# Expert tiles of 256 rows with a turned second product, and the shared expert's second product turned, ahead of the tiles

### Which function is being tuned?

```python
D, H, E, TOPK = (128, 512, 8, 2)            # T = 8 * 256 = 2048 tokens
x = x + xattn(layernorm(x), ctx, ctx, ...)
normed = hidden * rsqrt(var + 1e-08) * norm_weight      # hidden = layernorm(x)
shared = maximum(normed @ sw1 + sb1, 0.0) @ sw2 + sb2
probs = sigmoid(flat @ router_w.T)
scores, idx = top_k(probs, TOPK)
w = scores / (sum(scores, -1) + 1e-06)
h = maximum(einsum('td,edh->teh', flat, ew1) + eb1[None], 0.0)
eo = einsum('teh,eho->teo', h, ew2) + eb2[None]
routed = einsum('teo,te->to', eo, comb)     # comb: w at the two chosen experts
x = x + shared + routed
```

### Which lines change?

An expert tile has 256 rows (`TW`), and the list has 23 tiles. Its two halves are turned one after the other, and both products have 256 moving columns. The second product is turned: weights stationary, hidden values moving, so that its result has the outputs on partitions. VectorE adds the bias there, TensorE turns it back in two halves, ScalarE scales it, and GpSimd scatters each half. VectorE copies both weights of a tile's expert, 1,024 columns, to `w12`. The shared expert's second product is turned alike (512 moving columns) and turned back by `back`; its bias is added by ScalarE, and all four chunks come ahead of the tiles or among the first three. Blank runs and ends are 256 rows long. TensorE no longer reads the expert of a tile.

```diff
-    R = T + P
+    TW = 2 * P
+    R = T + TW
...
-    SLT = TOPK * T // P + E - 1
+    SLT = TOPK * T // TW + E - 1
...
-    XG = 10
+    XG = 8
     YW = 4
-    ZT = E + E
+    ZE = 2 * E
+    ZT = ZE + 2 * (E - 1)
     NCOL = HB + 3
...
-    xs_d = nc.dram_tensor("sorted_scratch", (E * R + E * P, ROW), F32, kind="Internal").ap()
+    xs_d = nc.dram_tensor("sorted_scratch", (E * R + (E - 1) * TW, ROW), F32, kind="Internal").ap()
...
-        LATE = SH - HB
-        SUM_BANK = [4, 5, 4, 7]
+        SUM_BANK = [4, 5, 4, 6]
...
-                r = sp.value_load(starti[0:1, i:i + 1], min_val=0, max_val=E * R + (E - 1) * P)
+                r = sp.value_load(starti[0:1, i:i + 1], min_val=0, max_val=E * R + (E - 2) * TW)
                 if i >= XG:
-                    sp.wait_ge(scattered[(i - XG) % YW], 16 * ((i - XG) // YW + 1))
-                nc.sync.dma_start(xg[i % XG][:], xs_d[bass.ds(r, P), :]).then_inc(xg_in[i % XG], 16)
+                    sp.wait_ge(scattered[(i - XG) % YW], 32 * ((i - XG) // YW + 1))
...
-                pool.wait_ge(ty_out, t + 1)
-                gp.indirect_dma_start(eo_d, bass.IndirectOffsetOnAxis(xg[t % XG][:, DST:DST + 1].bitcast(U32), 0),
-                                      ysw[t % YW][:], None).then_inc(scattered[t % YW], 16)
+                for s in range(2):
+                    pool.wait_ge(ty_out, 2 * t + s + 1)
+                    gp.indirect_dma_start(eo_d, bass.IndirectOffsetOnAxis(xg[t % XG][:, s, DST:DST + 1].bitcast(U32), 0),
+                                          ysw[t % YW][:, s, :], None).then_inc(scattered[t % YW], 16)
...
+            def turned_sum(c):
+
+                act.wait_ge(rest_in, 16 * 7)
+                act.wait_ge(down_done, HB * (c + 1))
+                wait(act, back_full, c)
+                a.activation(shT[:], ps[:, SUM_BANK[c], :], ACT.Identity, bias=sb2c[:]).then_inc(turned_out, 1)
+
...
+            turned_sum(0)
+            for n in range(8, 12):
                 relu_shared(n)
                 fill_tail(n - 8 + E // 2)
+                if n == 10:
+                    turned_sum(1)
+            for n in range(12, SH):
+                relu_shared(n)
+                if n == 14:
+                    turned_sum(2)
 
             act.wait_ge(tables, 1)
...
-                    a.activation(tx[i % 2][:], ps[:, 7 * (i % 2), 0:P], ACT.Copy, scale=cols[:, NW:NW + 1]).then_inc(tx_out, 1)
+                    a.activation(tx[i % 2][:], ps[:, 7 * (i % 2), 0:TW], ACT.Copy, scale=cols[:, NW:NW + 1]).then_inc(tx_out, 1)
...
-                    wait(act, ty_out, t - 2)
-                    a.activation(b2w[t % 3][:], b2B[:, e[-1], :], ACT.Copy, scale=xg[t % XG][:, WT:WT + 1]).then_inc(b2w_out, 1)
-
-            act.wait_ge(bias_in, 16)
-            slot_tiles(act, cycle, e0, 0)
-
-
-            for n in range(LATE, SH):
-                relu_shared(n)
+                if there(i - 3):
+                    t = i - 3
+                    act.wait_ge(ty_full, t + 1)
+                    if t >= YW:
+                        act.wait_ge(scattered[t % YW], 32 * (t // YW))
+                    for s in range(2):
+                        a.activation(ysw[t % YW][:, s, :], ps[:, 6, s * P:(s + 1) * P], ACT.Copy,
+                                     scale=xg[t % XG][:, s, WT:WT + 1]).then_inc(ty_out, 1)
+
+            cycle(0, window(e0, 0))
+            cycle(1, window(e0, 1))
+            turned_sum(NC - 1)
+            slot_tiles(act, cycle, e0, 2)
...
                 c, j = n // HB, n % HB
-                k = SUM_BANK[c]
-                if j == 0 and c >= 2:
-                    pe.wait_ge(shared_out, c - 1)
+                if j == 0 and c == 2:
+                    pe.wait_ge(shared_out, 1)
+                if j == 0 and c == 3:
+                    pe.wait_ge(lg_out, B)
                 pe.wait_ge(relu_out, n + 1)
-                if j == 0:
-                    mm(ps[:, k, :], ones[1][0:2, :], sb2hl[:].rearrange("p t d -> p (t d)"), start=True, stop=False)
+                mm(ps[:, SUM_BANK[c], :], w2s[:, j, :], sh[j][:], start=(j == 0), stop=(j == HB - 1)).then_inc(down_done, 1)
+
+            def back(c):
+
+                pe.wait_ge(turned_out, c + 1)
                 for t in range(CH // P):
-                    last = mm(ps[:, k, t * P:(t + 1) * P], sh[j][:, t * P:(t + 1) * P], w2s[:, j, :],
-                              start=False, stop=(j == HB - 1 and t == CH // P - 1))
-                last.then_inc(down_done, 1)
+                    last = tr(ps[:, SUM_BANK[c], t * P:(t + 1) * P], shT[:, t * P:(t + 1) * P], ident[:])
+                last.then_inc(back_full, 1)
 
             pe.wait_ge(w_split, 1)
-            pe.wait_ge(sb2_out, 1)
-
             places(B - 4)
             turns(2 * B - 1, (0, 1))
             project(B - 2)
@@ -926,20 +947,29 @@
             mm(CNT, ones[1][:], run[B % 2][:, 0, :], start=True, stop=True).then_inc(cnt_full, 1)
             places(B - 1)
             up(8)
-            for n in range(9, LATE):
+            back(0)
+            for n in range(9, 13):
                 down(n - 4)
                 up(n)
-            down(LATE - 4)
-
-            def cycle(i, e):
+            up(13)
+            back(1)
+            for n in range(14, SH):
+                down(n - 5)
+                up(n)
+            down(11)
+            down(12)
+
+            def cycle(i):
                 if there(i):
                     pe.wait_ge(xg_in[i % XG], 16 * (i // XG + 1))
                     wait(pe, tx_out, i - 1)
-                    tr(ps[:, 7 * (i % 2), 0:P], xg[i % XG][:, 0:D], ident[:]).then_inc(tx_full, 1)
+                    for s in range(2):
+                        last = tr(ps[:, 7 * (i % 2), s * P:(s + 1) * P], xg[i % XG][:, s, 0:D], ident[:])
+                    last.then_inc(tx_full, 1)
                 if there(i - 1):
                     t = i - 1
                     pe.wait_ge(tx_out, t + 1)
-                    pe.wait_ge(w1_out, t + 1)
+                    pe.wait_ge(w12_out, t + 1)
                     for j in range(HB):
                         if j == 0:
                             wait(pe, thA_out, t - 1)
@@ -947,39 +977,42 @@
                             wait(pe, thB_out, t - 1)
                             if t == 1:
                                 pe.wait_ge(shared_out, NC - 1)
-                        last = mm(ps[:, 1 + 2 * (t % 2) + j // 2, (j % 2) * P:(j % 2 + 1) * P],
-                                  w1[t % 3][:, j * P:(j + 1) * P], tx[t % 2][:], start=True, stop=True)
+                        last = mm(ps[:, 1 + 2 * (t % 2) + j // 2, (j % 2) * TW:(j % 2 + 1) * TW],
+                                  w12[t % 3][:, j * P:(j + 1) * P], tx[t % 2][:], start=True, stop=True)
                         if j % 2 == 1:
                             last.then_inc(tup_full, 1)
+                if there(i - 3):
+                    t = i - 3
+                    pe.wait_ge(yT_ev, t + 1)
+                    wait(pe, ty_out, 2 * t)
+                    if t == 0:
+                        pe.wait_ge(shared_out, NC)
+                    for s in range(2):
+                        last = tr(ps[:, 6, s * P:(s + 1) * P], yT[t % 2][:, s * P:(s + 1) * P], ident[:])
+                    last.then_inc(ty_full, 1)
                 if there(i - 2):
                     t = i - 2
-                    wait(pe, ty_out, t - 1)
+                    wait(pe, yT_ev, t)
                     for j in range(HB):
                         if j == 0:
                             pe.wait_ge(thA_out, t + 1)
                         if j == 2:
                             pe.wait_ge(thB_out, t + 1)
-                        last = mm(ps[:, 5 + t % 2, 0:D], hT[t % 2][:, j, :], W[:, e[-2], H + j * P:H + (j + 1) * P],
+                        last = mm(ps[:, 5, 0:TW], w12[t % 3][:, H + j * P:H + (j + 1) * P], hT[t % 2][:, j, :],
                                   start=(j == 0), stop=(j == HB - 1))
                     last.then_inc(td_full, 1)
 
-            pe.wait_ge(w_in, 32 * E)
             pe.wait_ge(tables, 1)
-            e0 = experts(pe, 0)
-            down(LATE - 3)
-            cycle(0, window(e0, 0))
-            down(LATE - 2)
-            cycle(1, window(e0, 1))
-            down(LATE - 1)
-            slot_tiles(pe, cycle, e0, 2)
-
-            up(LATE)
-            up(LATE + 1)
-            up(LATE + 2)
-            down(LATE)
-            up(LATE + 3)
-            for n in range(LATE + 1, SH):
-                down(n)
+            down(13)
+            cycle(0)
+            back(2)
+            down(14)
+            cycle(1)
+            down(15)
+            cycle(2)
+            back(NC - 1)
+            for i in range(3, SLT + 3):
+                cycle(i)
...
-                wait(dve, tup_full, 2 * (i - 2))
-                v.tensor_copy(w1[i % 3][:], W[:, e, 0:H]).then_inc(w1_out, 1)
+                wait(dve, td_full, i - 2)
```

(115 more changed lines are left out.)

### What did one profiled run look like?

The page is one execution under the profiler, slowest core; times in us unless marked ns, Lnnn a source line. Parts: engine busy times, 40 slices in busy tenths (PEclk is TensorE's granted clock), DMA queues, the critical chain, the costliest instruction groups (busy, mean ns, idle before and its releaser), DMA issues.

```text
span 242.1 us, 5698 instructions
## 1 busy us (share of the span) xinstructions
PE 220.7 (91%) x1637; PEld 178.8 (74%) x1637; DVE 165.5 (68%) x574; ACT 133.0 (55%) x335; POOL 115.7 (48%) x188
## 2 busy tenths in 40 slices
PE   5988899999999999999999977999999999999930
PEld 4864566666666657556869857999999999999820
DVE  2686687979987878788766850676657676766154
ACT  2228676767474757756624322666666666666400
POOL 2626415163548584757747730244455544546300
PEclk9999999999999999999999997999999999999995
DMA  5983808172405030121031132222232222211295
GB/s 190 350 275 97 238 1 262 51 238 73 136 22 156 17 99 5 50 73 38 22 122 45 60 113 56 68 69 66 76 86 67 68 70 77 69 45 37 47 326 180
DMA packets 23712, 25.06 MB, mean 104 GB/s; under 512 B 4025, under 2 KB 18186, under 8 KB 23682
## 3 DMA queue, kind: packets, MB, share of 16 engines
q1 hardware_dynamic: 20596, 19.61, 27.4%
q0 software_dynamic: 2272, 4.72, 6.0%
q10 hardware_dynamic: 814, 0.37, 0.5%
HBM read 17.84 MB, written 6.85 MB: 102 GB/s over the span
## 4 chain that ended last, share of the span: by engine, by line
PE 74%; DVE 10%; DMA 6%; ACT 3%; issue 2%; SPq 1%; ACTq 1%; POOL 0%; POOLq 0%; DVEq 0%
PE ps L950 14%; PE ps L962 14%; PE ps L763 10%; PE ps L728 9%; PE ps L746 6%; PE ps L884 4%; DVE mx L1051 3%; PE ps L696 3%; DMA eo<-expert_out_scratch 3%; PE ps L938 2%; DVE mx L1054 2%; ACT probs L561 1%; PE ps L710 1%; DVE pT L1062 1%; DMA rows<-in_L_ffn_sb_dram 1%
## 5 line engine op out<-in xcount | busy, mean ns | idle before, releaser
L536 POOL DMA_INDIRECT expert_out_scratch<-ysw,xg x39 | 37.3, 957 | 47.8 <-DVE ysw L1257 47.5
L465 POOL DMA_INDIRECT sorted_scratch<-yr,sloti x32 | 32.2, 1007 | 23.8 <-DVE sloti L1138 16.4
L1264 DVE TENSOR_SCALAR hT<-ps,bT 128x128 f32<-128x128 f32 x78 | 23.8, 346 | 27.9 <-PE ps L950 27.7
L950 PE MATMUL ps<-tx,w 128*128 128x128 f32 x312 | 41.9, 277 | 0.3 <-DVE xa L1144 0.3
L962 PE MATMUL ps<-W,hT 128*128 x312 | 41.2, 275 | 0.0
L950 PEld LDWEIGHTS ps<-tx,w 128*128 128x128 f32 x312 | 38.6, 194 | 0.4 <-DVE xa L1144 0.4
L962 PEld LDWEIGHTS ps<-W,hT 128*128 128x128 f32 x312 | 38.0, 192 | 0.0
L571 ACT COPY pT<-ps 128x512 f32<-128x512 f32 (+2 forms) x48 | 23.4, 545 | 14.3 <-PE ps L746 14.1
L667 ACT ACTIVATE hT<-ps,bT 128x128 f32<-128x128 f32 x78 | 24.5, 363 | 11.8 <-PE ps L950 11.7
L746 PE MATMUL ps<-ident,probs 128*128 128x128 f32 x208 | 30.3, 279 | 0.3 <-ACT pT L571 0.3
L728 PE MATMUL ps<-cT,q 64*128 64x512 f32 (+2 forms) x128 | 26.9, 526 | 2.2 <-ACT probs L561 2.2
(11 more groups left out here) (183 smaller groups left out, 365.6 us busy)
## 6 DMA issues: line engine op xcount, KB each, us to landing
W<-in_L_ffn_ew_dram SPq DMA_DIRECT2D x16, 256.0 KB, 4.7
craw<-in_ctx_dram SPq DMA_DIRECT2D x8, 384.0 KB
cpv<-in_ctx_dram SPq DMA_DIRECT2D x8, 384.0 KB
xg<-sorted_scratch SPq DMA_DIRECT2D x39, 66.0 KB, 1.9
eo<-expert_out_scratch SPq DMA_DIRECT2D x8, 256.0 KB, 5.0
out_dram<-xa SPq DMA_DIRECT2D x4, 256.0 KB, 2.9
xa<-in_x_dram SPq DMA_DIRECT2D x1, 768.0 KB, 5.7
expert_out_scratch<-ysw,xg POOLq DMA_INDIRECT x39
```

The costliest lines, as they stand in the source:

```text
L465: gp.indirect_dma_start(xs_d, bass.IndirectOffsetOnAxis(sloti[b % 2][:, s, k:k + 1], 0), yr[b % YB][:, s, k, :], None).then_inc(sorted_in[ ...
L536: gp.indirect_dma_start(eo_d, bass.IndirectOffsetOnAxis(xg[t % XG][:, DST:DST + 1].bitcast(U32), 0), ysw[t % YW][:], None).then_inc(scatte ...
L950: last = mm(ps[:, 1 + 2 * (t % 2) + j // 2, (j % 2) * P:(j % 2 + 1) * P], w1[t % 3][:, j * P:(j + 1) * P], tx[t % 2][:], start=True, stop= ...
L1264: last = v.tensor_scalar(hT[t % 2][:, j, :], ps[:, 2 + 2 * (t % 2), (j - 2) * P:(j - 1) * P], bT[:, j, bass.ds(e[-1], 1)], 0.0, ALU.add, A ...
```

### What were the times without the change?

| | |
|---|---|
| time, median of 3 | 242.31 us (240.24 to 245.55) |
| the profiled execution: own time, span | 243.8 us, 242.1 us |
| TensorE busy, weight loads | 220.7 us (91%), 178.8 us (74%) |
| VectorE, ScalarE, GpSimd busy | 165.5, 133.0, 115.7 us |
| share of TensorE in the chain that ended last | 74% |
| TensorE busy from 155 to 230 us | 75.0 of 75 us |
| TensorE idle ahead of the turns of tiles (L938) | 3.3 us, released by the load of sorted rows |
| last product of the last tile to the last sum | 223.95 to 239.48 us |
| shared chunk 3 on TensorE, after the tiles | 224.7 to 231.2 us |
| ScalarE, 128x256 eviction from PSUM (L556) | 0.47 us |
| VectorE, 128x512 weight copy (L1246) | 0.47 us |

### What was predicted before the run?

TensorE was taken to set the time: plus 15 to 24 us for tiles, 2 to 3 for the shared chunk, 2 at the end, minus under 1 for tables, sum plus 19 to 28 us; 265 us predicted, range 255 to 273.

### Faster or slower?

The kernel now needs 8.4% more time.

The changed kernel takes 262.16 us (median of 4, 260.5 to 263.78), against 242.59 us for the kernel before (median of 4). The ratio is 1.0841, with a 95% interval of 1.0712 to 1.0970: 8% slower.

The account below looks back on a forecast made before the run.

Parts of the forecast that it names:

- the tile stage: Expert tiles on TensorE: 23 wide tiles take 89 to 98 us against 74 us before, plus 15 to 24 us.
- Columns, not loads: TensorE products: time goes with columns, a wider tile does not hide weight loads; 256 columns take 0.21 to 0.24 us.
- The early rows: TensorE instructions near the start: two of 256 columns take 0.85 us, four of 128 columns 0.86 us.
- The upper part of the range: Expert tiles: up to 0.24 us per 256-column instruction, 4.3 us a tile, 98 us for 23 tiles.
- its new form: Shared expert's products: nothing lost by the new form, with the same columns plus turning back.
- the last chunk: Shared expert, ahead of the tiles: 6.5 us of formerly hidden TensorE work, partly filling a 3.3 us wait, adds 2 to 3 us.
- The end: After the last tile: an eviction, two turns and a second scatter of 0.96 us, plus 2 us.
- its least estimate: Expert tiles: the lowest time given to a 256-column instruction, 0.21 us.
- smaller tables: Smaller tables in the changed kernel give back under 1 us.

### Why was the prediction right?

**The main cause.** The kernel is 19.6 us slower (262.16 against 242.59 us; ratio 1.0841, 1.0712 to 1.0970) because the tile stage is bound by TensorE, and TensorE has more columns to stream: 23 tiles of 3.89 us take 89.5 us, where 39 tiles of 1.895 us took 73.9 us, so 15.6 us more. Three parts make that up. First, the list covers 5,888 rows instead of 4,992, since every expert can leave almost a whole wide tile unfilled: with the kernel before and a list of 46 narrow tiles, the same 5,888 rows, the time was 257.05 us against 243.75 us, plus 13.3 us. Second, wide instructions give back very little: an instruction of 256 columns takes 0.216 us and two of 128 columns 0.223 us, which for 23 tiles of 16 instructions is 2.6 us. Third, turning the result back adds two turns a tile, 0.22 us, or 5.1 us in all: 13.3 - 2.6 + 5.1 = 15.8 us, against 15.6 us from the steps. With the turned second product taken out again and the tiles left at 256 rows the kernel took 256.49 us, 12.7 us over the kernel before in its own session. The rest of the 19.6 us lies at the end (about 2.9 us) and in the place of the shared expert's last chunk (0 to 2 us).

**Columns, not loads.** The prediction read from early instructions that 256 columns cost twice as much as 128, gave 0.21 to 0.24 us to one, and so 15 to 24 us to the tile stage. An instruction took 0.216 us and the stage 15.6 us more, at the low edge. That edge had been added up a little high: with 0.21 us a tile is 16 x 0.21 + 4 x 0.11 = 3.8 us, not 3.9 us, and the stage 14 us. The upper part of the range was not needed: a pair of 256 columns at 57.03 us before had its followers start 0.53 us later, 0.27 us for each, but a row of eight does not pay that. The early rows were weaker evidence than the prediction took them for. They compare two instructions of a product with four turns, at half rate (0.43 and 0.215 us), and could not show that the ratio holds at full rate. It does: 0.216 against 0.1115 us is a ratio of 1.94, and two instructions of 512 columns, the shared expert's turned product, take 0.86 us. The Trainium skill, in "TensorE: Matmul & The Clock Gate", section "Wait — 56ns, not 53.3ns?", has back-to-back matmuls of N columns start N divided by 2.4 GHz apart, plus about 2.5 ns, once the clock is at its higher level. Here the cost also goes with N, but each of the two instructions of a 32-bit product takes (0.216 - 0.112) / 128 = 0.8 ns a column, twice 1/2.4 ns, and about 7 ns beside it; the measurement decides.

**The shared expert.** The prediction said that its new form costs nothing and that the last chunk, 6.5 us of TensorE work moved ahead of the tiles, costs 2 to 3 us beyond the wait that it fills. The first holds: a chunk's second product took four times 0.89 us and 0.42 us for its bias, and takes four times 0.86 us and 0.44 us for the turns back. The chunk was a little longer than was said, as its products reach to 231.9 us in the kernel before, which from 224.70 us makes 7 us:

```profile
229.08 2.84 PE L884 MATMUL ps<-w2s,sh 128*128 128x128 f32 x24
```

From the counts to the first turn it was 2.8 us more. What the prediction left out is what came back: TensorE no longer waits 3.3 us there, and so it no longer drops to half rate behind the wait, which had cost 1.3 us in the sixteen product instructions behind it. With the shared expert's change alone the kernel took 244.19 us against 243.75 us, a ratio of 1.0036 (0.9985 to 1.0087). So this term of the sum was sized too high: minus 0.4 to plus 2.1 us were measured where 2 to 3 us had been given.

**The two parts together.** The wide tiles alone, with the shared expert put back, took 264.45 us, plus 20.7 us. Their last blank end lands later (4.45 us instead of 2.35 us), TensorE waits 5.65 us and its granted clock is 0.50 from 149 to 155 us. In the full change TensorE has the last shared chunk to work on there, and its clock stays at 1.00. The medians say 1 to 2 us of help (20.7 + 0.4 against 19.6 us), but the intervals overlap; the trace shows the mechanism, the times do not settle its size.

**The end.** The prediction added 2 us for the last tile's eviction, turns and second scatter. The last product starts 1.1 us after the end of the one before it (235.74 + 1.74 us to 238.59 us), as it waits for the turn ahead of it, and the way from the last product to the first load of expert rows is 2.2 us longer. Of these 3.3 us the step of 3.89 us already counts 0.4 us of turns, so 2.9 us are new. The loads and last sums behind took 13.0 us, 0.9 us less than in the execution before (228.26 to 242.1 us). That is not the change's: in the kernel before with the list of 46 tiles, whose end is the old one, they took 13.0 us too (240.94 to 253.9 us).

**The sum.** Plus 19 to 28 us were predicted, with 265 us as the most likely time. It came out at the low edge, because the wide instruction cost little more than its least estimate and the shared expert almost nothing. The under 1 us that smaller tables were to give back is shown by no run on its own.

### What carries over to other kernels?

Before a tile is widened, look for two shapes of the same instruction in the trace and compare the distances between their starts: where time goes with columns, a wider tile brings only the padding of a coarser list, here 7 narrow tiles' worth or 13 us. A turned product that must be turned back has to save more than the turns; 0.05 us against 0.22 us a tile is read off two rows. Work that was hidden at the end can move into a wait of the limiting engine at little cost, here 7 us of it for 0 to 2 us, because filling the wait also keeps that engine's clock up.

### What did the runs show of the hardware that I had not expected?

In the first 15 us TensorE's rate differs from execution to execution, and the granted clock does not always say so. Before, four turns took 0.86 us at 11.49 us, while the windows from 6 to 14 us gave a clock of 1.00; after, the same four took 0.44 us, also at 1.00. In the run of the wide tiles alone the record did fall, to 0.82 from 6 to 10 us and 0.75 from 10 to 14 us. The distance between starts is the safer reading: 0.11 us for a turn is the level of 2.4 GHz, 0.22 us that of 1.2 GHz, as behind the long wait of that same run, where two turns took 0.43 us at a recorded 0.50. The Trainium skill warns of this in "TensorE: Matmul & The Clock Gate", section "Seeing it yourself": clock events in traces have been seen to be unreliable. The trace agrees, with 1.00 recorded where instructions took twice their time. The spans before and after part by 2.1 us there, as much as the shared expert's change can be worth at most. That the same instructions can go either way shows in the wide tiles without the turned product, whose start is that of the changed kernel: its second group of scores starts at 17.01 us instead of 16.14 us, with half rate from 8.2 to 11.3 us.

The later fall is in the records: after TensorE had been idle for 5.65 us its clock was 0.50, which is 1.2 GHz, until about 155 us, and then returned to 1.00. Behind shorter waits it was 0.50 too, from 147 to 149 us: behind 3.3 us in the kernel before, and behind 2.9 us with the list of 46 tiles.
